# Four layers of graph attention and routed experts on one core: other sides, other steps, norms split between two engines

## The edit

In layers 2 and 3 the sides become 16, 24, 24 graphs, as layers 0 and 1 have them; they were 24, 24, 16. All times in WINDOWS, RELOAD, PACE and FINISH have new values, so the lists of the engines have another order. In layer 0 ScalarE wrote both blocks of each normed half; now VectorE writes the first and ScalarE the second, as in the other layers. The other edits (masks on VectorE, matmuls to warm up) are switched off by an empty list and a zero.

```diff
-SIDE = [[0, 0, 1, 1, 1, 2, 2, 2]] * 2 + [[0, 0, 0, 1, 1, 1, 2, 2]] * 2
+SIDE = [[0, 0, 1, 1, 1, 2, 2, 2], [0, 0, 1, 1, 1, 2, 2, 2], [0, 0, 1, 1, 1, 2, 2, 2], [0, 0, 1, 1, 1, 2, 2, 2]]
...
-ALL_BY_ACT = [0]
+ALL_BY_ACT = []
...
-WINDOWS = [[(5.616, 6.958), (7.274, 9.267), (10.821, 11.478)],
-           [(4.893, 7.494), (7.577, 9.072), (10.734, 12.016)],
-           [(5.693, 6.945), (8.846, 10.773), (10.821, 13.659)],
-           [(6.133, 6.801), (8.458, 10.925), (14.305, 18.71)]]
-RELOAD = [12.333, 12.103, 13.839]
+WINDOWS = [[(5.436, 7.101), (7.426, 9.182), (10.782, 12.097)],
+           [(5.217, 7.573), (7.816, 9.016), (10.244, 12.211)],
+           [(5.052, 7.542), (7.633, 9.927), (9.964, 12.503)],
+           [(5.246, 7.337), (7.659, 11.049), (11.365, 13.765)]]
+RELOAD = [12.529, 12.731, 13.246]
...
-FINISH = [(31.753, 32.915), (32.746, 35.592), (33.736, 36.664), (37.56, 40.193), (39.707, 41.576), (43.215, 43.469), (51.928, 44.469), (54.276, 56.38)]
+FINISH = [(31.978, 32.115), (33.252, 34.518), (34.442, 36.399), (34.991, 40.409), (40.794, 40.95), (41.266, 41.318), (42.422, 43.785), (46.308, 47.02)]
...
+MASKS_BY_DVE = []
+
+WARM, WARM_HALVES = 0, 5
```

More of the change, by code:

```diff
@@ L512, in block_rows @@
     return ap[block:block + 1, :, :].rearrange("b p c -> p (b c)")
-WINDOWS = [[(5.616, 6.958), (7.274, 9.267), (10.821, 11.478)],
-           [(4.893, 7.494), (7.577, 9.072), (10.734, 12.016)],
-           [(5.693, 6.945), (8.846, 10.773), (10.821, 13.659)],
-           [(6.133, 6.801), (8.458, 10.925), (14.305, 18.71)]]
-RELOAD = [12.333, 12.103, 13.839]
-KNOTS = np.arange(-1.75, 3.51, 0.25)
-PACE = [[-0.556, -0.038, -0.084, -0.271, -0.081, 0.183, -0.018, -0.018, 0.234, 0.007, -0.054, 0.08, 0.208, 0.134, 0.015, -0.002, 0.236, 0.145, 0.012, -0.026, 2.048, 2.722],
[3 rows of a table removed]
-FINISH = [(31.753, 32.915), (32.746, 35.592), (33.736, 36.664), (37.56, 40.193), (39.707, 41.576), (43.215, 43.469), (51.928, 44.469), (54.276, 56.38)]
+WINDOWS = [[(5.436, 7.101), (7.426, 9.182), (10.782, 12.097)],
[3 more added lines that the diff above has]
+RELOAD = [12.529, 12.731, 13.246]
+KNOTS = np.arange(-1.75, 3.51, 0.25)
+PACE = [[-0.442, -0.647, -0.522, -0.529, -0.632, -0.275, -0.094, -0.083, -0.093, -0.274, -0.001, -0.073, -0.104, 0.101, 0.044, -0.072, -0.107, 0.119, 0.238, 0.502, 7.101, 10.145],
[3 rows of a table added]
+FINISH = [(31.978, 32.115), (33.252, 34.518), (34.442, 36.399), (34.991, 40.409), (40.794, 40.95), (41.266, 41.318), (42.422, 43.785), (46.308, 47.02)]
 def load_x(s, S, T, R):
@@ L558, in loads_sync, with mask_halves @@
         load_x(s, S, T, R)
-def mask_pool(g, S, T, R, op):
+MASKS_BY_DVE = []
+WARM, WARM_HALVES = 0, 5
+def mask_halves(g, S, T, R, op):
     for u in T.us:
@@ L1077, in pool @@
         yield T.at(-0.6)
-        mask_pool(g, S, T, R, ALU.is_equal)
+        mask_halves(g, S, T, R, ALU.is_equal)
         yield T.at(0.02)
@@ L1097, in pe, with steps_pe @@
     def pe(self, pe):
+        R = self.R
+        for at in self.steps_pe(pe):
+            yield at
+            if 0 < self.T.n < WARM_HALVES and WARM:
+                pe.wait_ge(self.S["fold_row"], 1)
+                for _ in range(WARM):
+                    pe.matmul(R.X.xy[0][:, 0:P], R.ones_b, R.tri_b, start=True, stop=True)
+    def steps_pe(self, pe):
         S, T, R = self.S, self.T, self.R
@@ L1230, in masks, with masks_dve @@
     def masks(self, g):
-        mask_pool(g, self.S, self.T, self.R, self.MASK)
+        if self.T.k not in MASKS_BY_DVE:
+            mask_halves(g, self.S, self.T, self.R, self.MASK)
+    def masks_dve(self, v):
+        if self.T.k in MASKS_BY_DVE:
+            mask_halves(v, self.S, self.T, self.R, self.MASK)
     def cleaned(self, g):
@@ L1311, in dve @@
         yield from self.norm(v, 0.08, 0.36, R.xw, EPS, "ln_in_shift", xn_of(R), "xn")
+        yield T.at(0.4)
+        self.masks_dve(v)
         yield T.at(0.83)
```

## The computation

```python
x = x + _L0_gnn_ref(_layernorm(x), adj, ...)   # attention, then norm, product, norm, product, norm
x = x + _L0_ffn_ref(_layernorm(x), ...)        # top-2 of 8 experts, hidden 512
x = x + _L1_gnn_ref(_layernorm(x), adj, ...)
x = x + _L1_ffn_ref(_layernorm(x), ...)        # top-1 with a capacity, hidden 512
x = x + _L2_gnn_ref(_layernorm(x), adj, ...)
x = x + _L2_ffn_ref(_layernorm(x), ...)        # top-2, hidden 512
x = x + _L3_gnn_ref(_layernorm(x), adj, ...)
x = x + _L3_ffn_ref(_layernorm(x), ...)        # top-2, hidden 256
```

## The kernel as it stood

| | before |
|---|---|
| median of 3 runs, us | 1900.16 (1895.28 to 1905.03) |
| profiled execution, us | 1907.06 |
| its span, us | 1905.3 |
| PE, PEld busy | 81%, 75% |
| DVE, ACT, POOL busy | 67%, 63%, 59% |
| mean granted clock of TensorE | 0.895 |

### Its profile

The page is one execution under the profiler, slowest core; times in us unless marked ns, Lnnn a source line. Parts: engine busy times, 40 slices in busy tenths (PEclk is TensorE's granted clock), DMA queues, the critical chain, the costliest instruction groups (busy, mean ns, idle before and its releaser), DMA issues. The chain is left out here.

```text
span 1905.3 us, 42549 instructions
## 1 busy us (share of the span) xinstructions
PE 1548.3 (81%) x11925; PEld 1421.5 (75%) x11949; DVE 1267.5 (67%) x5028; ACT 1197.9 (63%) x3624; POOL 1122.8 (59%) x1044
## 2 busy tenths in 40 slices
PE   3666689889868997999869689969998988869770
PEld 2455579779757996879769579958998987858670
DVE  5668774856575547887786874596767895676441
ACT  3566677777856665666657557656776776756450
POOL 2135651546457307767587786367607777577776
PEclk8767789999988998999989789979999998969895
DMA  4411231234134327343233643144324356326562
GB/s 121 134 46 59 70 109 50 86 106 117 62 102 127 89 66 215 114 122 102 88 116 96 190 126 99 61 129 138 114 68 141 111 155 174 117 81 195 167 176 91
DMA packets 253848, 215.77 MB, mean 113 GB/s; under 512 B 38441, under 2 KB 207026, under 8 KB 253618
## 3 DMA queue, kind: packets, MB, share of 16 engines
q1 hardware_dynamic: 213426, 133.29, 23.6%
q0 software_dynamic: 28672, 58.78, 10.6%
q10 hardware_dynamic: 11520, 20.98, 3.0%
HBM read 119.85 MB, written 93.06 MB: 112 GB/s over the span
## 5 line engine op out<-in xcount | busy, mean ns | idle before, releaser
L938 ACT ACTIVATE sb_x_hT<-hid,sb_wall 128x128 f32<-128x128 f32 x1830 | 533.4, 379 | 338.3 <-PE hid L891 324.1
L482 POOL DMA_INDIRECT routed_rows<-sb_send,sb_slot x448 | 471.6, 1053 | 283.7 <-DVE sb_slot L471 152.1
L500 POOL DMA_INDIRECT sb_yin<-expert_rows,sb_slot_y x448 | 447.8, 999 | 244.2 <-issue 133.4
L903 PE MATMUL xy<-sb_wall,sb_x_hT 128*128 x3660 | 516.7, 281 | 31.6 <-ACT sb_x_hT L938 18.6
L891 PE MATMUL hid<-sb_x_xT,sb_x_w 128*128 128x128 f32 x3660 | 513.9, 281 | 20.3 <-DVE sb_x_w L964 10.2
L903 PEld LDWEIGHTS xy<-sb_wall,sb_x_hT 128*128 128x128 f32 x3660 | 456.0, 193 | 53.9 <-issue 52.7
L891 PEld LDWEIGHTS hid<-sb_x_xT,sb_x_w 128*128 128x128 f32 x3660 | 464.5, 196 | 27.7 <-ACT sb_x_xT L931 16.4
L964 DVE COPY sb_x_w<-sb_wall 128x512 f32 (+1 forms) x532 | 225.7, 430 | 340.7 <-PE hid L891 311.4
L971 DVE TENSOR_TENSOR sb_x_y<-xy,sb_b 128x128 f32<-128x128 f32 x532 | 117.6, 281 | 91.4 <-PE xy L903 90.4
L622 PE MATMUL ps<-sb_const,sb_xn 128*128 128x128 f32 x384 | 69.4, 323 | 108.1 <-ACT sb_xn L264 80.9
L622 PEld LDWEIGHTS ps<-sb_const,sb_xn 128*128 128x128 f32 x384 | 50.0, 163 | 120.9 <-ACT sb_xn L264 84.9
(11 more groups left out here) (243 smaller groups left out, 2539.5 us busy)
## 6 DMA issues: line engine op xcount, KB each, us to landing
sb_x_row<-routed_rows SPq DMA_DIRECT2D x532, 64.0 KB
expert_rows<-sb_x_y SPq DMA_DIRECT2D x124, 256.0 KB
sb_adj<-adj SPq DMA_DIRECT2D x64, 256.0 KB, 3.3
residual<-sb_xw ACTq DMA_DIRECT2D x64, 256.0 KB, 2.5
sb_xin<-residual SPq DMA_DIRECT2D x64, 256.0 KB, 2.8
sb_wall<-F_w SPq DMA_DIRECT2D x48, 256.0 KB
routed_rows<-sb_pad SPq DMA_DIRECT2D x120, 64.0 KB, 1.6
routed_rows<-sb_send,sb_slot POOLq DMA_INDIRECT x448
```

What stands on the lines that cost most here:

```text
L482: g.indirect_dma_start(R.xbuf[T.side], bass.IndirectOffsetOnAxis(ap=R.slot[:, c, n:n + 1], axis=0), R.send[u][:, j, :], None).then_inc(S[f ...
L500: g.indirect_dma_start(y[:, j, c, :], None, R.ybuf[k % 2][side][0:TILES[k][side] * P, :], bass.IndirectOffsetOnAxis(ap=R.slot_y[:, c, n:n ...
L903: last = pe.matmul(y, X.hT[n % 2][:, c * P:(c + 1) * P], R.wall[:, bass.ds(e * Y.WB + (Y.H + c * P), P)], start=(c == 0), stop=(c == Y.NC ...
L938: last = a.activation(X.hT[n % 2][:, cs], X.hid[n % 2][:, cs], func, bias=R.wall[:, bass.ds(e * Y.WB + (Y.WC + c), 1)])
```

## A guess before measuring

TensorE was taken to set the pace where streams and mixing overlap, starved in gaps between streams. 1900 - 22 (layer 2) - 1 (layer 3 with the end) + 6 (layer 0) = 1883, raised to 1887 us for unfilled gaps; range 1850 to 1925.

## On the chip

The kernel now needs 1.8% less time.

The kernel after takes 1868.62 us (median of 4 runs, 1865.41 to 1876.89), the kernel before 1901.39 us in the same series; the ratio is 0.9823, with a 95% interval of 0.98 to 0.9846. So it is 1.8% faster, clear of the noise, and by more than the forecast 1887 us; the range from 1850 to 1925 held the time.

A forecast was written before the change was run, and what follows sets the result against it.

The forecast's parts named there:

- Layer 0's norms: Layer 0: VectorE takes over four normed graphs per norm, 6.4 us a half, while already busy 62 of 75 us; +6 us.
- Gaps of layers 2 and 3: Streams starting a half earlier win back 22 us in layer 2, 21 in layer 3; earlier last sends save some 20.
- 20 us for 16 more tiles: Layer 3's last stream grows from 39 to 55 tiles, costing about 20 us.
- The end: Behind the last stream GpSimd gathers 48 times instead of 32, 1.26 us apart, costing 20 us more.
- The strongest way to the other side: Mixing, not the side, holds gaps open; nothing won there, longer end stays with 20 us: 1920 us; slower overall 0.31.
- a discount of 4 us: Whole kernel: not all of a gap is ever filled, so the summed 1883 us was raised to 1887 us.

## Afterwards

### Why the prediction was right in its direction and wrong in its size

The main cause of the measured gain is that layer 0's norms (each half of 8 graphs is normed in two blocks) are split between VectorE and ScalarE. It is the only part of the change that was shown to pay alone (the late layers alone did not, and the early steps were not tried alone): made alone in the kernel before, it gave 1890.4 us, 0.9936 of before (0.9913 to 0.9959). It moves the end of layer 0's last stream of expert tiles by 18 of the 36 us between the two profiled executions. With it alone undone the kernel took 1901.3 us, 0.9982 of before (0.9961 to 1.0003), so no clear gain is left. That last result alone would not single it out: with the steps of layers 0 and 1 alone put back the kernel took 1899.0 us (0.9967), and with sides and steps of layers 2 and 3 and the finish put back 1912.6 us (1.004), so the whole 1.8% needs all three. (The kernel before took 1905 to 1906 us beside these runs.)

In every trace with split norms layer 0's last stream ends at 689 to 695 us, whichever steps are used, and in every one with ScalarE alone at 704 to 720. The one exception is the run in which ScalarE was given other work in place of what it had lost, told below.

Point by point, with what the traces of before and after show:

- **Layer 0's norms, forecast +6 us: -18 us. This is the step that failed, with its sign.** I read VectorE's 62 busy us of 75 as a limit, put +6 us for the layer because VectorE takes over 6.4 us a half, and never counted what ScalarE gives up. But a busy share does not say who waits. ScalarE writes the norm and is also the engine that takes a next step of the same half, the copy of the transposed blocks, and what is still in its queue delays that copy. With the split kept and four passes of no use put behind ScalarE's own block, so that the blocks were ready as early as ever, the kernel took 1898.9 us (0.9988 of before, 0.9959 to 1.0018), and layer 0 ended at 719 us, where it ends when ScalarE writes both blocks (719.5), and not at 693. So it is ScalarE's time that counts, not how early the block is there. Between those two kernels VectorE's 25 us more in the stretch from 75 to 250 us cost nothing. The later copies account for about three quarters of the 26 us (an estimate); where the rest is lost is not shown. The Trainium skill, "Perfetto Trace Analysis", section "Optimizing Scalar/DVE Operations", says that where an operation can run on either engine, handing it to ScalarE may make sense if VectorE is saturated. Here VectorE, at 134 of 175 us before, took more work and the kernel got faster, so a high share short of full was no reason against it.
- **Layer 1, not in the forecast: -10 us.** I took the new steps of the early layers for neutral. They are not good by themselves: with them and the old late layers, layer 1 took 367 us against 349 before; with the old early steps and the new late layers, 365 and 366. Only both together give 338 to 339. The layers are woven, layer 2's mixing under layer 1's last stream, and the steps of one layer were good only beside those of the next. With only the late layers new, the 17 us lie in layer 1's second and third stream (4 and 8 us longer) and in the pause between them (4 us); which piece of work is in the way was not looked into.
- **Gaps of layers 2 and 3, forecast -22, -21 and -20 us, less 20 us for 16 more tiles, so -43 to the end of the last stream: -27 us.** I said that sides of 16, 24, 24 graphs let streams start earlier and fill the pauses. The pauses did close, and the size was off. By VectorE's timeline, from each stream's first weight copy to its last result, the pauses ahead of the six late streams fell from 176 to 72 us, far more than the 43 us that I read from two windows; but the streams themselves grew from 617 to 693 us with the same number of tiles. I counted the filled pause as won and left out that the work that fills it would slow the stream. The likely reason is that mixing which had run in the pauses now shares TensorE and ScalarE with the tiles; no run tests it. Sides and steps were changed together there, and which of them closes the pauses stays open.
- **The end, forecast +20 us for 16 more gathers: +19 us.** From the last stream's end to the end it is 72 us, before 53. GpSimd issues 48 gathers behind the stream, one every 1.26 us. Right, and so were the 20 us for 16 more tiles: the last stream took 58 us before and 79 after.
- **The strongest way to the other side** was that the mixing holds the pauses open and the longer end stays, 1920 us. The end stayed, but the pauses closed.

So -18 -10 -27 +19 makes -36 us in the spans, where I had +6, 0, -43 and +20, and a discount of 4 us. Two misses of opposite sign hid each other in part: the late layers gave 16 us less, the early ones 34 us more.

### What to carry to other kernels

Before moving work between two engines, do not compare their busy shares; ask which of them has the next step of the same chain in its queue, and take the work from that one, even if the other is fuller. Where programs are woven by a list of times, cut the span at marks that every version has (the last result of each stage) and compare parts: here the parts of eight traces agree to a few us (layer 0 with ScalarE alone to 16), while the totals hide what layers 2 and 3 gain. A pause that is filled by other work gives back less than its length, since that work then runs beside the stream that came out of the pause.

### What the runs showed of the hardware

Between 75 and 250 us of the kernel before, 17 of VectorE's 320 single operations on 8 numbers a partition take over a microsecond, 25.8 us together, each beside a GpSimd operation that adds or multiplies a block. From the timeline:

```profile
213.24 1.28 POOL L1089 TENSOR_TENSOR sb_sc<-sb_sc,sb_lnf_w 128x512 f32<-128x512 f32 x1
213.31 1.24 DVE L224 TENSOR_TENSOR sb_ln<-sb_stats 128x8 f32<-128x8 f32 x1
...
214.60 1.16 DVE L225 SCALAR_TENSOR_TENSOR sb_ln<-sb_ln 128x8 f32<-128x8 f32 x1
...
221.02 0.17 DVE L225 SCALAR_TENSOR_TENSOR sb_ln<-sb_ln 128x8 f32<-128x8 f32 x1
```

L224, on 8 numbers a partition, ends with GpSimd's 1.28 us operation that began just ahead of it; L225 took 1.16 us beside the next one, and 0.17 us at 221.02 with GpSimd on no such operation. The Trainium skill, "SBUF — State Buffer", section "Who interferes with whom", says that a VectorE instruction with two inputs in SBUF contends with a GpSimd instruction that reads SBUF, that the pair of ports they share is an exclusive lock, and that the order of issue decides which of them waits. These rows agree. At 0.17 us each the 17 operations would be busy for some 3 us, so about 23 of VectorE's 134 busy us in that stretch look like waiting that counts as busy (an estimate). It fits that more work for VectorE cost nothing there; that this is the reason was not tested.
